# Causal attention with two-part f32r rows and two heads side by side

## The diff under test

- The projection stores q and k in two f32r parts in place of three bf16 parts; the second rounding on ScalarE and the third part on GpSimd are gone.
- A head has 48 rows (three products of parts) and two rows for the negated maximum. Two heads lie on partitions 0 to 63 and 64 to 127, and their scores are issued one after the other into two banks; one exponential covers both. The mask is added by products of 64 rows and 64 columns.
- A group is worked in two phases: the second half of the queries first (against all keys), then the first half. The maxima of one phase are turned and loaded while those of the next are made.
- The maxima made during a group are those of the next group alone; the opening makes those of group 0, and its turn stands after the first phase and three more.
- The outputs are copied undivided by ScalarE with the sums of the exponentials; VectorE inverts the sums once and divides ahead of the output projection, where ScalarE made a copy.

```diff
-        parts = [sb(f"parts{p}", [P, 2, 3, TOK], BF16) for p in range(2)]
+        parts = [sb(f"parts{p}", [P, 2, 2, TOK], F32R) for p in range(2)]
...
-                act.wait_ge(rest, N + (START + 1))
-                nc.scalar.copy(parts[p][:, :, 1, :], prod[p][:, 2:4, :]).then_inc(middle, 1)
...
-                pool.wait_ge(middle, N + (START + 1))
-                nc.gpsimd.tensor_tensor(parts[p][:, :, 2, :], prod[p][:, 2:4, :], parts[p][:, :, 1, :], ALU.subtract).then_inc(low, 1)
...
-ROWS = 6 * HD
+ROWS = 3 * HD
...
-        q_rows = [sb(f"q_rows{i}", [P, GH, S], BF16) for i in range(NBUF)]
-        k_rows = [sb(f"k_rows{i}", [P, GH, S], BF16) for i in range(NBUF)]
+        q_rows = [sb(f"q_rows{i}", [P, 2, S], F32R) for i in range(NBUF)]
+        k_rows = [sb(f"k_rows{i}", [P, 2, S], F32R) for i in range(NBUF)]
...
-        scores = [ctx.enter_context(nc.psum_tensor(f"att_scores{i}", [P, D], F32)) for i in range(NBANK)]
-        ring = [ctx.enter_context(nc.psum_tensor(f"att_ring{i}", [P, D], F32)) for i in range(NBANK)]
-        o_bank = [ctx.enter_context(nc.psum_tensor(f"att_o{i}", [P, D], F32)) for i in range(2)]
+        scores = [ctx.enter_context(nc.psum_tensor(f"att_scores{i}", [P, 2, D], F32)) for i in range(2)]
+        ring = [ctx.enter_context(nc.psum_tensor(f"att_ring{i}", [P, D], F32)) for i in range(NRING)]
+        o_bank = ctx.enter_context(nc.psum_tensor("att_o", [P, D], F32))
...
+        HALF_OF = (1, 0)
+        TILES_OF = [(half, j) for half in HALF_OF for j in range((half + 1) * HALF)]
...
+        def opening_plan():
+            first, second = ([("max", 0, phase, u) for u in UNITS[phase]] for phase in range(2))
+            return first + second[:BEHIND] + [("turn", 0)] + second[BEHIND:]
+
+        def vector_plan(G):
+            if is_last(G):
+                return [("turn", 1)]
+            first, second = ([("max", 1, phase, u) for u in UNITS[phase]] for phase in range(2))
+            return (first[:BEHIND] + [("turn", 1)] + first[BEHIND:]
+                    + second[:BEHIND] + [("turn", 0)] + second[BEHIND:])
...
+                rows = slice(s * 64, s * 64 + ROWS)
+                nc.tensor.matmul(bank[:, 0:w], q_rows[buf][rows, pr, i * P:(i + 1) * P],
+                                 k_rows[buf][rows, pr, half * D:half * D + w], start=True, stop=True).then_inc(ring_ready, 1)
...
+            def score(G, buf, x, pr, first):
+                half, j = TILES_OF[x]
+                a, z = queries(x)
+                at_least(pe, exped, G * (2 * NX) + (2 * x + pr - 1))
+                for s in (first, 1 - first):
+                    rows = slice(s * 64, s * 64 + ROWS + 2)
+                    last = nc.tensor.matmul(scores[pr][:, s, 0:z - a], k_rows[buf][rows, pr, j * P:(j + 1) * P],
+                                            q_rows[buf][rows, pr, a:z], start=True, stop=True, skip_group_check=True)
+                if x in DIAGONAL:
+                    for c in range(2):
+                        for s in (first, 1 - first):
+                            rows = slice(s * 64, s * 64 + 64)
+                            last = nc.tensor.matmul(scores[pr][:, s, c * 64:c * 64 + 64], causal[rows, c, :], ident_b[rows, :],
+                                                    start=False, stop=True, skip_group_check=True)
+                last.then_inc(scored, 1)
...
+                nc.scalar.copy(dst.rearrange("p t (h d) -> p t h d", h=GH), o[:, :, :, 0:HD])
+                nc.scalar.copy(g.sums[:, tiles, bass.ds((G1 % 8) * GH, GH)], o[:, :, :, HD]).then_inc(o_taken, 1)
...
+                    for pr in range(2):
+                        act.wait_ge(scored, G * (2 * NX) + (2 * x + pr + 1))
+                        nc.scalar.activation(probs[x % NPROB][:, 2 * pr:2 * pr + 2, 0:z - a], scores[pr][:, :, 0:z - a], ACT.Exp,
+                                             scale=float(HD) ** -0.5).then_inc(exped, 1)
...
+            def divide(s, t, T, p):
+                at_least(dve, xt_ready, T - 1)
+                nc.vector.tensor_tensor(xn[p][:].rearrange("p (h d) -> p h d", d=HD), g.vo[:, t, :].rearrange("p (h d) -> p h d", d=HD),
+                                        g.sums[:, t, :].unsqueeze(2).broadcast_to((P, HEADS, HD)), ALU.mult).then_inc(xn_ready, 1)
```

More of the change, by code:

```diff
@@ L426, in normalise @@
                 if not normed[s]:
-                    nc.scalar.copy(xn[p][:], g.vo[:, t, :]).then_inc(xn_ready, 1)
                     return
+                if s and isinstance(t, int) and t == 0 and not normed[s - 1]:
+                    act.wait_ge(xn_ready, T)
                 act.wait_ge(rstd_ready, T + normed_before(s) + 1)
@@ L589, in tile @@
                     gates(s, T, p)
+                near = neighbour(kinds, s, t, 3)
+                if near is not None and not normed[near[0]]:
+                    divide(near[0], near[1], T + 3, 1 - p)
                 if back is not None:
@@ L603, in _ @@
                 both(T)
+            if not normed[0]:
+                own.then_wait(dve, nc.vector.reciprocal(g.sums[:], g.sums[:]))
+                for T in range(3):
+                    divide(0, T, T, T % 2)
             rest_of_x(0, 0)
@@ L899, in attention @@
     NBUF = 3
-    NBANK = 3
+    NRING = 3
+    NPROB = 4
+    HALF = D // P
+    BEHIND = 3
     with ExitStack() as ctx:
@@ L935, in attention @@
[L935 to L950, removed]
+        LANDED = 4 * 16
+        HALF_OF = (1, 0)
@@ new lines, in attention, with queries @@
+        TILES_OF = [(half, j) for half in HALF_OF for j in range((half + 1) * HALF)]
+        TURN_AT = 2 * HALF
+        O_AT = (0, 3)
+        NX = len(TILES_OF)
+        DIAGONAL = [x for x, (half, j) in enumerate(TILES_OF) if j // HALF == half]
+        UNITS = [[(pr, s, i, half) for i in range(of * HALF, (of + 1) * HALF) for half in range(of + 1)
+                  for pr in range(2) for s in range(2)] for of in HALF_OF]
+        FIRST, SECOND = len(UNITS[0]), len(UNITS[1])
+        def queries(x):
+            half, j = TILES_OF[x]
@@ L954, in keys @@
             return min((i + 1) * P - half * D, D)
[L956 to L990, removed]
+        def is_first(G):
+            return isinstance(G, int) and G == 0
+        def is_last(G):
+            return isinstance(G, int) and G == GROUPS - 1
@@ new lines, in attention, with vector_base, turned, pieces @@
+        OPENING = len(opening_plan())
+        ROUND = len(vector_plan(1))
+        def vector_base(G):
+            return G * ROUND + OPENING
+        def turned(G, phase):
+            return vector_base(G) + vector_plan(G).index(("turn", phase)) + 1
+        def pieces(x):
+            a, z = queries(x)
+            if z - a <= 2 * P:
+                return [(a, z)]
+            return [(a, a + 2 * P), (a + 2 * P, z)]
+        ACT_NS, ACT_FIXED, PE_COL, DVE_NS, DVE_FIXED, HOP, PE_HOP, MASK_NS, LATER = 0.80, 110, 1 / 2.4, 1.042, 80, 130, 260, 180, -300
@@ L992, in woven @@
         def woven(G):
-            columns = 1 / 2.4
             main = []
[L998 to L1006, removed]
@@ L1007, in woven @@
-            main.append((("value", QT - 1, 1), 4 * P * columns))
-            plan = list(enumerate(ring_plan(G)))
+            for x in range(NX):
+                main += [("score", x, 0), ("score", x, 1)]
+                if x >= 2 or not is_first(G):
+                    main += [("value", x - 2, piece) for piece in range(len(pieces((x - 2) % NX)))]
+                if x in O_AT and not is_first(G):
+                    main.append(("o", O_AT.index(x)))
+            plan = [("ring", n, what) for n, what in enumerate(vector_plan(G))]
@@ L1009, in woven @@
             out, clock = [], 0.0
-            exp_done, ring_free, vector_free = [], [0.0] * NBANK, 0.0
-            scalar_free = 800.0 if not is_first(G) else 0.0
+            exp_done, value_done = {}, {}
+            scalar, vector, copied = 0.0, 0.0, 0.0
+            free = [0.0] * NRING
+            slot = 0
             while main or plan:
@@ L1049, in woven @@
-            return out
-        def turns(eng, turn, steps=None, per=0):
-            turn(0, 0, 0)
+                    ring_at = free[slot % NRING]
+                    if plan[0][2][0] == "turn":
+                        ring_at = max(ring_at, vector + LATER)
+                if ring_at <= max(clock, main_at) and not (main and main[0][0] == "o" and main_at <= max(clock, ring_at)):
+                    ring_item = plan.pop(0)
+                    out.append(ring_item)
+                    what = ring_item[2]
+                    if what[0] == "max":
+                        w = keys(what[3][2], what[3][3])
+                        clock = max(clock, ring_at) + max(60, w * PE_COL + 10)
+                        vector = max(vector, clock + PE_HOP) + w * DVE_NS + DVE_FIXED
+                    else:
+                        clock = max(clock, ring_at) + 110
+                        vector = max(vector, clock + PE_HOP) + 300
```

(185 more changed lines are left out.)

323 lines of the change are left out of this document (149 added, 174 removed).

## The program it belongs to

```python
def _L1_attn_ref(x, wq, wk, wv, wo):           # H = 32 heads of HD = 16
    q, k, v = ((x @ w).reshape(b, s, H, HD) for w in (wq, wk, wv))
    q, k = _apply_rotary(q, cos, sin), _apply_rotary(k, cos, sin)
    scores = jnp.einsum('bqhd,bkhd->bhqk', q, k) / sqrt(HD)
    scores = jnp.where(causal, scores, finfo.min)
    probs = softmax(scores, axis=-1)
    out = jnp.einsum('bhqk,bkhd->bqhd', probs, v).reshape(b, s, d)
    return out @ wo

x = x + _L1_attn_ref(_layernorm(x), ...)       # the fifth of six layers
```

## The kernel as it stood

| What | Value |
|---|---|
| time, median of 3 runs | 1172.02 us (1170.26 to 1173.03) |
| the profiled execution: its own time, its span | 1172.38 us, 1170.5 us |
| busy of the span: TensorE, VectorE, ScalarE, GpSimd | 1054.7, 779.3, 569.2, 281.5 us |
| mean granted clock of TensorE | 0.938 |
| exponentials (L1216), 768 | 328.3 us busy |
| masked maxima (L1272), 512; maxima of whole blocks (L1276), 256 | 248.8 and 176.0 us busy |
| scores for the maxima (L1120), scores by keys (L1144), 768 each | 235.1 and 230.6 us busy |
| values (L1159), 1536 records; masks (L1148), 512 | 160.8 and 109.6 us busy |

### One profiled run, no edit

The page is one execution under the profiler, slowest core; times in us unless marked ns, Lnnn a source line. Parts: engine busy times, 40 slices in busy tenths (PEclk is TensorE's granted clock), DMA queues, the critical chain, the costliest instruction groups (busy, mean ns, idle before and its releaser), DMA issues. The chain is left out here.

```text
span 1170.5 us, 23699 instructions
## 1 busy us (share of the span) xinstructions
PE 1054.7 (90%) x6366; PEld 653.7 (56%) x6366; DVE 779.3 (67%) x2303; ACT 569.2 (49%) x1186; POOL 281.5 (24%) x514
## 2 busy tenths in 40 slices
PE   1799999999899999079999899989989999998998
PEld 1688788888678788013344344434433444436887
DVE  2677666775556666187888788868867888803464
ACT  1444445443223333006466566656656666784332
POOL 1244777442235665620000000000000000000031
PEclk7799999999889999558799999999998999999999
DMA  8500000000003233544323224333331443000012
GB/s 260 178 1 0 1 0 1 0 1 1 36 16 94 81 97 91 107 90 56 56 43 48 44 39 56 56 58 56 46 50 22 56 56 56 3 1 1 0 55 90
DMA packets 46056, 58.67 MB, mean 50 GB/s; under 512 B 12136, under 2 KB 24808, under 8 KB 45936
## 3 DMA queue, kind: packets, MB, share of 16 engines
q1 hardware_dynamic: 39360, 55.27, 22.9%
q10 hardware_dynamic: 6576, 1.99, 1.1%
HBM read 40.07 MB, written 16.78 MB: 49 GB/s over the span
## 5 line engine op out<-in xcount | busy, mean ns | idle before, releaser
L1216 ACT ACTIVATE att_probs<-att_scores 128x512 f32<-128x512 f32 (+3 forms) x768 | 328.3, 494 | 191.3 <-PE att_scores L1148 169.8
L1272 DVE CUSTOM_DVE_ANT_0 att_ring<-att_ring,att_behind 128x128 f32<-128x128 f32 (+3 forms) x512 | 248.8, 501 | 70.9 <-PE att_ring L1120 62.6
L1120 PE MATMUL att_ring<-att_k_rows,att_q_rows 96*128 96x512 bf16 (+3 forms) x768 | 235.1, 350 | 40.1 <-DMA att_k_rows<-k_parts 31.0
L1144 PE MATMUL att_scores<-att_q_rows,att_k_rows 99*128 99x512 bf16 (+3 forms) x768 | 230.6, 338 | 22.2 <-issue 12.1
L1120 PEld LDWEIGHTS att_ring<-att_k_rows,att_q_rows 96*128 96x128 bf16 x768 | 67.0, 99 | 205.9 <-DVE att_part_max L1272 95.6
L1276 DVE TENSOR_REDUCE att_part_max<-att_ring 128x1 f32<-128x512 f32 x256 | 176.0, 687 | 8.6 <-PE att_ring L1120 8.1
L1159 PE MATMUL att_o<-att_probs,att_v_rows 128*32 128x512 f32 (+3 forms) x1536 | 160.8, 497 | 0.0
L1241 POOL COPY att_v_rows<-v_then_o 128x512 f32 (+1 forms) x16 | 9.8, 613 | 485.5 <-PE att_o L1159 485.4
L1144 PEld LDWEIGHTS att_scores<-att_q_rows,att_k_rows 99*128 99x128 bf16 x768 | 74.6, 99 | 85.6 <-ACT att_probs L1216 40.7
L1148 PE MATMUL att_scores<-att_ident_b,att_causal 128*128 128x128 bf16 x512 | 109.6, 222 | 0.0
L375 PE MATMUL ffn_y_bank<-w_hi,ffn_xt_lo 128*128 128x512 f32 x192 | 82.7, 430 | 1.6 <-DVE x L562 1.6
(11 more groups left out here) (170 smaller groups left out, 1860.9 us busy)
## 6 DMA issues: line engine op xcount, KB each, us to landing
att_q_rows<-q_parts SPq DMA_DIRECT2D x96, 128.0 KB, 4.4
att_k_rows<-k_parts SPq DMA_DIRECT2D x90, 128.0 KB, 6.8
q_parts<-qkv_parts SPq DMA_DIRECT2D x48, 128.0 KB, 2.3
k_parts<-qkv_parts SPq DMA_DIRECT2D x48, 128.0 KB, 2.3
x<-in_L_attn_data SPq DMA_DIRECT2D x4, 1024.0 KB, 12.3
out<-x SPq DMA_DIRECT2D x16, 256.0 KB, 2.0
v_then_o<-in_L_ffn_W_base SPq DMA_DIRECT2D x1, 1024.0 KB, 6.7
mask_in<-in_L_attn_mask SPq DMA_DIRECT2D x1, 1024.0 KB, 9.3
```

What stands on the lines that cost most here:

```text
L1120: nc.tensor.matmul(bank[:, 0:w], q_rows[buf][0:ROWS, h, i * P:(i + 1) * P], k_rows[buf][0:ROWS, h, half * D:half * D + w], start=True, sto ...
L1144: last = nc.tensor.matmul(bank[:, 0:z - a], k_rows[buf][0:ROWS + 3, h, j * P:(j + 1) * P], q_rows[buf][0:ROWS + 3, h, a:z], start=True, st ...
L1216: nc.scalar.activation(probs[j % 2][:, h, a:z], scores[n % NBANK][:, 0:z - a], ACT.Exp, scale=float(HD) ** -0.5).then_inc(exped, 1)
L1272: nc.vector.tensor_tensor_reduce(out=bank[:, 0:w], in0=bank[:, 0:w], in1=behind[:, D - w:D], scale=1.0, scalar=NEG, op0=ALU.add, op1=ALU.m ...
```

## Measured

New time over old: 1.2494, so slower.

| | before | after |
|---|---|---|
| time, median | 1171.76 us (4 runs, 1170.26 to 1173.03) | 1464.54 us (4 runs, 1460.46 to 1466.07) |
| ratio, with its 95% interval | | 1.2494 (1.2463 to 1.2525) |
| span of the profiled execution | 1170.5 us | 1463.9 us |
| mean granted clock of TensorE | 0.938 | 0.698 |

The change made the kernel 25% slower.

The account below looks back on a forecast made before the run. TensorE's order of work was taken to bound the rounds, VectorE just below. Savings of 63 us (rounds), 5 (last group), 4 (hole), 3 to 5 (split), less 2 (division), made about 75: 1097 us, 8 in 10 between 1065 and 1145.

Parts of the forecast that it names:

- TensorE's order of work sets the rounds; the change takes roughly 4 of its 33 us away.: Attention rounds (15 groups, about 530 to 1033.21 us): TensorE sets the pace; two heads' scores side by side save it time.
- 15 x 4.2 = 63 us saved: Attention rounds: 4.2 us saved in each of 15 groups, 63 us together, the largest term of the forecast.
- 29.3 us a group.: Attention rounds: forecast time of one group of four heads after the change, from 33.5 us before.
- VectorE's floor of about 25 us a group stays, plus about 1 us.: Attention rounds: VectorE's work on unchanged maxima columns, just below TensorE's pace; negating and turning add about 1 us.
- The way to the other side: Attention rounds: heads fail to overlap, 0.19 us f32r loads stand in line; over 35 us a group, about 1195 us; slower 0.11.
- The small terms: Outside the rounds: last group 5 us, opening's hole 4 and shorter split 3 to 5 saved; division costs 2.
- The hole of about 4 us ahead of the first scores: End of the attention's opening, after the row maxima: a gap before the first scores, 4 us to be saved.
- the shorter split: End of the projections: splitting into parts gets shorter, saving 3 to 5 us.
- The last group: End of the attention, after the rounds: about 5 us to be saved.
- the division: Now ahead of the output projection: expected to cost 2 us.

## Review

### Why the prediction was wrong

It forecast 1097 us, between 1065 and 1145, and faster with a chance of 0.85. Measured were 1464.5 us, 25% slower.

**The main cause: the half clock of TensorE, from products on too few rows together with two halts a group.** The change leaves a head 48 rows for the maxima and 50 for the scores, where the kernel before had 96 and 99 of the array's 128. Nearly all the rounds then ran at a granted clock of 0.50, and one of the fifteen groups took 51.3 us on average against 33.1. Two edits of the changed kernel, each alone and both together, show it. One pads each head's rows with zeros. The other lets ScalarE copy the turned outputs out of their bank one step earlier, so that TensorE no longer waits for that bank twice a group (14 waits, 17.8 us in all, from 600 to 1000 us of the kernel after).

| | outputs taken as in the change | outputs taken one step earlier, without these two waits |
|---|---|---|
| 48 and 50 rows a head | 1464.5 us, clock 0.70 | 1402.8 us, clock 0.73 |
| padded by zeros to 62 and 64 rows | 1354.2 us, clock 0.80 | 1162.5 us, clock 0.95 |

Padding alone gave back 110 us, the earlier copies alone 62 us, both together 302 us. Either cause alone is enough to hold the clock down. With 48 and 50 rows and these two waits gone it was 0.50 from 600 to 700 us, where TensorE had no halt and counted 99.2% busy; with 62 and 64 rows and the waits in place it was 0.60 in the same stretch. With both mended it was 0.98. Three halts of 3.29 to 4.70 us were left between 600 and 1000 us of that kernel, and behind each the clock was at 1.00 again within 7 us. (The clocks in the table are means over the whole execution.)

**"TensorE's order of work sets the rounds; the change takes roughly 4 of its 33 us away."** This is the step that failed. TensorE did set the rounds. But the sum took the clock of the kernel before (0.97 from 600 to 700 us) as given. Half the rows for each product was read as a saving, and it was enough to keep the clock at 0.50. The term of 15 x 4.2 = 63 us saved became 274 us lost.

**"29.3 us a group."** Too low even at the full clock. With both edits a group took 31.2 us at a clock of 1.00, against 31.6 us of the kernel before at that clock; the fifteen groups took 31.9 us on average against 33.1, so about 1 us was saved and not 4. Changes between shapes of products account for part of the rest. Timeline of the kernel with both edits, at the full clock:

```profile
867.21 0.50 PE L1180 MATMUL att_ring<-att_k_rows,att_q_rows 62*128 62x512 f32 x1
...
867.64 0.64 PE L1237 MATMUL att_o<-att_probs,att_v_rows 128*32 128x256 f32 x8
...
868.21 0.38 PE L1180 MATMUL att_ring<-att_k_rows,att_q_rows 62*128 62x256 f32 x1
...
868.52 0.64 PE L1237 MATMUL att_o<-att_probs,att_v_rows 128*32 128x256 f32 x8
```

From a maximum of 512 columns to the piece of values behind it takes 0.43 us from start to start, where products of one shape follow each other at 0.23 us: 0.2 us lost. The values come in 20 pieces a group (2560 records, 8 a piece, 16 groups) against 12 before (1536 records). By an estimate from these numbers, 8 more pieces at 0.2 us make 1.6 of the 1.9 us between 29.3 and 31.2; no run tried fewer pieces. The same loss shows in the kernel before when its maxima alone are cut to 48 rows: a group at the full clock grew from 31.6 to 35.3 us, while a cut to 66 rows, which leaves the shape, kept 31.6. The Trainium skill, "TensorEngine Tiling (Array Packing)" (Key Properties), says that a change of tiling mode, unlike one of the tile alone, drains TensorE. The trace agrees with the 0.2 us.

**"VectorE's floor of about 25 us a group stays, plus about 1 us."** Right: 26.6 us a group busy (53.14 us in two groups) with both edits, and 26.9 in a group of the kernel before at the full clock. It did not set the pace, since TensorE was 98% busy.

**The way to the other side** was put as heads that do not overlap and weight loads that stand in line, 1195 us. The heads did overlap: a score and a maximum on the two halves of the rows started 0.12 us apart. A slower kernel was foreseen, but not its cause, and not a tenth of its size (23 of 293 us).

**The small terms.** The hole of about 4 us ahead of the first scores was closed, as said, and the first loads of the attention began 3.8 us sooner (481.23 us, 485.03 before), as the 3 to 5 us for the shorter split had it. Together they were to bring 7 to 9 us; the first scores came 4.9 us sooner (524.6 us, 529.5 before). The last group was to save about 5 us: it took 22.7 us in place of 24.8, and 20.2 us with both edits. The tail behind the attention grew by 3.6 us, where 2 were counted for the division.

What stays open: how the loss splits between rows and changes of shape when the kernel before has its maxima cut to 48 rows (1267.6 us, against 1188.6 us with 66). Nothing between 50 and 62 rows was tried, so the number at which the clock holds is not known, nor whether the rows of one product count or those of two side by side. Nor is it shown why a halt cost so much more with the two waits in place: padded alone, the kernel ran at 0.50 from about 805 to 855 us behind a halt of 1.43 us, with two more halts in that stretch.

### What to carry to other kernels

Packing two small products side by side halves the rows that each one uses; before counting the columns saved, ask whether the clock of TensorE will hold, and look at the granted clock of the stretch first when the time is off by far more than any term. Zero rows cost nothing in columns and held the clock up here, but only once the two waits a group were gone: look for banks that another engine frees late in its own order. A change between products of different shape cost 0.1 to 0.2 us here, so do not cut the work into more pieces than its order needs.

### What was not expected of the hardware

- TensorE ran at 0.50 from 600 to 700 us, and at 0.50 to 0.57 in each of fourteen groups, while its records filled 99.2% of those 100 us; the same instructions with zero rows added ran at 0.98.
- Either level can last, in the same instructions: the kernel before with maxima over 48 rows went through groups of 35.3 us at the full clock and of 60.6 and 62.6 us at the half one, in one execution.
- An f32r weight load of 128 columns took 0.19 us at the full clock and up to 0.33 us at the half one, against 0.10 us in bf16 at the full one.
